# Graph layer pairs: host-transposed inputs, bursts across graphs, pairs written out

## The diff under test

The host hands over x and the adjacency transposed. The transposes on TensorE, their evictions on ScalarE and the copy of the adjacency into `adjt_all` by DMA are gone; GpSimd writes the bfloat16 adjacency into `adjt_all` from the loaded float32 one, in place of widening a bfloat16 copy to float32. Float32 adjacency and x have four buffers in place of two. A selection burst covers two consecutive tiles of the pair's 26, also across its two graphs, so a pair has 13 bursts and not 14, and one of them has a drain in place of two. All iterations are written out, without the loop and its `nop` instructions. The position tables are new, and steps lag up to seven iterations in place of five.

```diff
-SPAN, DEPTH = 40.0, 5
+SPAN, DEPTH = 40.0, 7
-    ("AT", 0, 0): 5.892, ("M", 0, 0): 14.208, ("XT", 0, 0): 18.330, ("M", 0, 1): 19.948, ("V", 0, 0): 20.480,
+    ("V", 0, 0): 23.066, ("SQ", 0, 0): 34.829, ("M", 0, 0): 36.132, ("V", 1, 0): 41.972, ("M", 0, 2): 43.701,
...
-            sp.dma_start(x_tok[0][:], x[0].rearrange("(h p) d -> p h d", p=P)).then_inc(x_ld[0], 16)
+            sp.dma_start(x_t[0][0:D, :], x_tr[0]).then_inc(x_ld[0], 16)
...
-            def adj_transpose(q, b, c, past):
-                empty(past)
-                pe.wait_ge(adj_ld[b], q(16, 16))
-                for half in range(H):
-                    for nh in range(H):
-                        o = pool_ps[:, c + half * N + nh * P:c + half * N + (nh + 1) * P]
-                        i = pe.transpose(o, adj_in[b][:, nh, half * P:(half + 1) * P], ident[:])
-                i.then_inc(filled, 1)
...
+            def select_tiles(q, d):
+                def one_group(b, i, u, at):
+                    rows, t = slice(PAT * u, PAT * (u + 1)), i % 2
+                    return pe.matmul(main_ps[:, at:at + N], tab_t[b][rows, i * P:(i + 1) * P],
+                                     onehot[i // 2][rows, t * N:(t + 1) * N], start=True, stop=True)
+                s0 = q(2 * SLOTS, 2 * d)
+                slots = [main_slot(s0), main_slot(s0 + 1)]
...
+                if some(n := folds_before(s0 - 1)):
+                    pe.wait_ge(folded, n)
+                if some(n := s0 - 1 - folds_before(s0 - 1)):
+                    pe.wait_ge(taken, n)
+                pair_of = [divmod(2 * d + n, SLOTS) for n in range(2)]
+                for b, i in pair_of:
+                    pe.wait_ge(emptied, through(later(pool_step(q, "M", b, i // 2), pool_step(q, "TP", b, i // 4))))
+                (b0, i0), (b1, i1) = pair_of
+                if b0 == b1:
+                    for b, i in pair_of:
+                        for u in range(GT):
+                            last = one_group(b, i, u, slots[u // 2] + u % 2 * BANK + i % 2 * N)
                 else:
-                    for u in (0, 1):
-                        one_group(u, NT - 1, slot(NT - 1) + u * BANK)
+                    for u in range(GT):
+                        b, i = pair_of[u // 2]
+                        one_group(b, i, u, slots[u // 2] + u % 2 * BANK)
                     pe.drain()
-                    for u in (2, 3):
-                        i = one_group(u, NT - 1, slot(NT - 1) + (u - 2) * BANK + N)
+                    for u in range(GT):
+                        b, i = pair_of[1 - u // 2]
+                        last = one_group(b, i, u, slots[1 - u // 2] + u % 2 * BANK + N)
...
-            def widen(q, b):
-                pool.wait_ge(emptied, through(pool_step(q, "AT", b)))
-                pool.tensor_tensor(adj_tf[:], adj_tb[b][:], zero[:].unsqueeze(2).to_broadcast([P, H, N]), ALU.add
-                                   ).then_inc(widened, 1)
+            def narrow(q, b):
+                pool.wait_ge(of_pair(adj_ld, q, b), q.j // 2 * 16 + 16)
+                pool.tensor_tensor(adj_of(q, b), of_pair(adj_f, q, b)[:],
+                                   zero[:].unsqueeze(2).to_broadcast([P, H, N]), ALU.add).then_inc(narrowed, 1)
...
-            for j in range(PAIRS[0], LOOP[0]):
-                pair(j)
-            with pe.Fori(LOOP[0], LOOP[-1] + 1) as j:
-                pair(j)
-            for j in range(LOOP[-1] + 1, PAIRS[-1] + 1):
+            for j in PAIRS:
                 pair(j)
```

More of the change, by code:

```diff
@@ L23 @@
 NG = NT * GT
-BURSTS = 7
+MATCHES = 7
+BURSTS = 13
 SLOTS = NT
@@ L63 @@
 BANK, OTHER_BANKS = 512, 2
-SPAN, DEPTH = 40.0, 5
+SPAN, DEPTH = 40.0, 7
 POOL_STEPS = {
[9 rows of a table removed]
[8 rows of a table added]
 }
 SELECT_STEPS = {
[L77 to L80, removed]
+    ("SELECT", 0, 0): 52.514, ("SELECT", 0, 1): 55.078, ("SELECT", 0, 2): 59.683, ("SELECT", 0, 3): 64.240,
+    ("SELECT", 0, 4): 67.212, ("SELECT", 0, 5): 68.687, ("SELECT", 0, 6): 70.381, ("SELECT", 0, 7): 74.025,
+    ("SELECT", 0, 8): 76.238, ("SELECT", 0, 9): 79.674, ("SELECT", 0, 10): 82.687, ("SELECT", 0, 11): 85.251,
+    ("SELECT", 0, 12): 89.612,
@@ L81 @@
 }
 ACT_STEPS = {
-    ("FIRST", 0, 0): 33.430, ("STD", 0, 0): 35.543, ("FIRST", 1, 0): 53.708, ("STD", 1, 0): 56.980,
-    ("LOG", 0, 0): 66.677, ("SQH", 0, 0): 84.825, ("NEW", 0, 0): 120.775, ("SQO", 0, 0): 170.312,
+    ("FIRST", 0, 0): 52.322, ("STD", 0, 0): 60.042, ("FIRST", 1, 0): 73.443, ("STD", 1, 0): 75.640,
+    ("LOG", 0, 0): 79.784, ("SQH", 0, 0): 105.547, ("NEW", 0, 0): 143.559, ("SQO", 0, 0): 194.749,
 }
 VECTOR_STEPS = {
-    ("TABLE", 0, 1): 16.677, ("TABLE", 0, 2): 18.031, ("TABLE", 0, 3): 19.929, ("TABLE", 0, 4): 20.772,
@@ L93 @@
[L93 to L96, removed]
+    ("TABLE", 0, 1): 37.260, ("TABLE", 0, 2): 40.078, ("TABLE", 0, 3): 44.427, ("TABLE", 0, 4): 55.073,
@@ new lines @@
+    ("TABLE", 1, 1): 62.355, ("TABLE", 1, 2): 64.003, ("TABLE", 1, 3): 65.692, ("TABLE", 1, 4): 66.756,
+    ("FOLD", 0, 1): 68.472, ("FOLD", 0, 2): 69.239, ("FOLD", 0, 3): 69.828, ("FOLD", 0, 4): 70.642,
+    ("FOLD", 0, 5): 71.487, ("FOLD", 0, 6): 71.993, ("FOLD", 0, 7): 72.132, ("FOLD", 0, 8): 72.134,
+    ("FOLD", 0, 9): 74.610, ("FOLD", 0, 10): 75.506, ("FOLD", 0, 11): 76.158, ("FOLD", 0, 12): 77.619,
+    ("EXT", 0, 0): 79.088, ("EXT", 0, 1): 80.757, ("FOLD", 1, 1): 84.149, ("FOLD", 1, 2): 87.366,
@@ L97 @@
+    ("FOLD", 1, 3): 87.765, ("FOLD", 1, 4): 91.289, ("FOLD", 1, 5): 91.964, ("FOLD", 1, 6): 93.043,
+    ("FOLD", 1, 7): 100.123, ("FOLD", 1, 8): 100.365, ("FOLD", 1, 9): 100.404, ("FOLD", 1, 10): 100.424,
+    ("FOLD", 1, 11): 101.280, ("FOLD", 1, 12): 101.511, ("EXT", 1, 0): 104.763, ("EXT", 1, 1): 106.298,
+    ("VARH", 0, 0): 123.104, ("CENTRE", 0, 0): 180.901, ("CENTRE", 0, 1): 199.076, ("VARO", 0, 0): 211.564,
 }
 GPSIMD_STEPS = {
-    ("WIDEN", 0, 0): 26.879, ("STAT", 0, 0): 47.446, ("WIDEN", 1, 0): 50.404, ("STAT", 0, 1): 50.891,
@@ L100 @@
[L100 to L104, removed]
+    ("NARROW", 0, 0): 0.439, ("NARROW", 1, 0): 28.226, ("STAT", 0, 0): 33.962, ("STAT", 0, 1): 56.137,
@@ L105 @@
+    ("STAT", 1, 0): 68.133, ("STAT", 1, 1): 69.951, ("RATT", 0, 0): 84.002, ("AMP", 0, 0): 92.114,
+    ("ATT", 0, 0): 95.030, ("YPART", 0, 0): 98.334, ("YH", 0, 0): 100.255, ("ROOTH", 0, 0): 110.074,
+    ("H", 0, 0): 113.955, ("M2R", 0, 0): 116.287, ("M2R", 0, 1): 118.617, ("RH", 0, 0): 126.049,
+    ("NARG", 0, 0): 127.497, ("PLUS", 0, 0): 145.829, ("MINUS", 0, 0): 147.292, ("ZPART", 0, 0): 163.630,
+    ("YO", 0, 0): 163.745, ("ROOTO", 0, 0): 196.228, ("OUT", 0, 0): 204.645,
 }
 SYNC_STEPS = {
-    ("LOAD_ADJ", 0, 0): 0.331, ("LOAD_X", 0, 0): 6.704, ("LOAD_ADJ", 1, 0): 25.340, ("KEEP_ADJ", 0, 0): 34.325,
@@ L108, with __init__ @@
-    ("LOAD_X", 1, 0): 37.712, ("KEEP_ADJ", 1, 0): 56.962, ("STORE", 0, 0): 168.923,
+    ("LOAD_X", 0, 0): 50.551, ("LOAD_ADJ", 0, 0): 52.325, ("LOAD_X", 1, 0): 56.584, ("LOAD_ADJ", 1, 0): 61.717,
+    ("STORE", 0, 0): 281.099,
 }
 PE_STEPS = POOL_STEPS | SELECT_STEPS
-LOOP = range(DEPTH + 1, NPAIR)
 PAIRS = range(0, NPAIR + DEPTH)
 class Pair:
-    def __init__(self, j, lag=0):
-        self.j, self.lag = j, lag
+    def __init__(self, j):
+        self.j = j
     def __call__(self, per, plus=0):
-        return self.j * per + (self.lag * per + plus)
+        return self.j * per + plus
@@ L125, in before @@
     def before(self):
[L127 to L151, removed]
+        return Pair(self.j - 1)
@@ L154, in due @@
 def due(place, j):
     full = sorted(place, key=lambda n: place[n] % SPAN)
-    return [(n, Pair(j, -int(place[n] // SPAN))) for n in full if exists(j, -int(place[n] // SPAN))]
-def pool_base(j):
-    return sum(len(due(POOL_STEPS, i)) for i in range(PAIRS[0], j))
-def pool_step(q, name, b=0, t=0):
[L167 to L176, removed]
@@ L179, in pool_places @@
[L179 to L191, removed]
+    return [(n, Pair(j - int(place[n] // SPAN))) for n in full if 0 <= j - int(place[n] // SPAN) < NPAIR]
@@ L194, in pool_place, with pool_steps @@
+def pool_steps():
+    steps = [(n, q.j) for j in PAIRS for n, q in due(POOL_STEPS, j)]
+    return {step: k for k, step in enumerate(steps)}
+POOL_STEP = pool_steps()
+def pool_step(q, name, b=0, t=0):
+    return POOL_STEP.get(((name, b, t), q.j), -1)
 def pool_place(q, n):
-    names = [m for m, _ in due(POOL_STEPS, q.j)]
-    bank, back = pool_places(q.j)[names.index(n)]
     k = pool_step(q, *n)
-    return k, bank * BANK, -1 if back < 0 else k + -back
+    return k, k % OTHER_BANKS * BANK, k - OTHER_BANKS
@@ L202, in first, with later, turned, through @@
+def later(a, b):
+    return max(a, b)
+def turned(q, b):
+    return max(pool_step(q, "TP", b, t) for t in range((NT + 3) // 4))
+def through(step):
+    return step + 1
+def stream(q, b, i):
+    return q(2 * SLOTS, b * SLOTS + i)
+def main_slot(s):
+    return s % 3 * 2 * BANK
+def folds_before(s):
+    return s - (s + SLOTS - 1) // SLOTS
+def burst_of(s):
+    return s // 2
```

(206 more changed lines are left out.)

37 lines of the change are left out of this document (8 added, 29 removed), and 15 rows, old and new, of the table POOL_STEPS.

## What the kernel has to compute

```python
h_mod = einsum('bnme,ed->bnmd', concat(h_i, h_j), W_pre) + b_pre
s1 = einsum('bnm,bnmd->bnd', adj, h_mod); s2 = einsum('bnm,bnmd->bnd', adj, h_mod * h_mod)
mean = s1 / deg; std = sqrt(relu(s2 / deg - mean * mean) + EPS)
mx = max(where(mask, h_mod, -NEG_BIG), axis=2); mn = min(where(mask, h_mod, NEG_BIG), axis=2)
m = concat([mean, mx, mn, std]); m_all = concat([m, m * log_deg / AVG, m * AVG / log_deg])
x = layernorm(x + concat([x, m_all]) @ W_post + b_post)
m = relu(relu(x @ W1 + b1) @ W2 + b2); msg = relu(adj @ m)
gi = msg @ W_ih.T + b_ih; gh = x @ W_hh.T + b_hh
r, z = sigmoid(i_r + h_r), sigmoid(i_z + h_z); n = tanh(i_n + r * h_n)
x = layernorm(x + (1 - z) * n + z * x)
```

## Baseline

| | |
|---|---|
| median of three runs | 738.45 us (738.11 to 738.99) |
| the profiled execution's own time | 739.39 us |
| its span | 737.6 us |
| busy TensorE, VectorE, ScalarE, GpSimd | 665.4, 607.0, 508.1, 394.5 us |
| share of the chain that ended last: TensorE, ScalarE, VectorE | 80%, 7%, 5% |
| mean granted TensorE clock | 0.963 |

### Profiler output for the unedited kernel

The page is one execution under the profiler, slowest core; times in us unless marked ns, Lnnn a source line. Parts: engine busy times, 40 slices in busy tenths (PEclk is TensorE's granted clock), DMA queues, the critical chain, the costliest instruction groups (busy, mean ns, idle before and its releaser), DMA issues.

```text
span 737.6 us, 18814 instructions
## 1 busy us (share of the span) xinstructions
PE 665.4 (90%) x6023; PEld 464.4 (63%) x6023; DVE 607.0 (82%) x685; ACT 508.1 (69%) x1008; POOL 394.5 (53%) x676
## 2 busy tenths in 40 slices
PE   4888999999999999999999999999999999999742
PEld 3565676767666676766666666766667676766521
DVE  3897988898889988888898989888988988889700
ACT  2654667777777778787777777787777777777411
POOL 0233536466664646566564646566564646666254
PEclk9997999999999999999999999999999999999955
DMA  3110001000102020100202020010202020010000
GB/s 95 41 30 22 27 20 33 5 1 16 45 1 59 1 58 1 41 16 0 57 0 57 0 57 0 20 37 0 57 0 57 0 56 1 4 35 3 15 8 14
DMA packets 33056, 18.25 MB, mean 25 GB/s; under 512 B 20472, under 2 KB 32890, under 8 KB 33018
## 3 DMA queue, kind: packets, MB, share of 16 engines
q1 hardware_dynamic: 31654, 17.46, 8.7%
q10 hardware_dynamic: 1364, 0.30, 0.2%
HBM read 11.46 MB, written 2.10 MB: 18 GB/s over the span
## 4 chain that ended last, share of the span: by engine, by line
PE 80%; ACT 7%; issue 5%; DVE 5%; POOL 1%; ACTq 1%; DMA 0%; POOLq 0%; SPq 0%; DVEq 0%
PE main_ps L533 31%; PE pool_ps L522 8%; PE pool_ps L511 7%; PE pool_ps L475 4%; PE pool_ps L625 4%; PE pool_ps L610 3%; PE pool_ps L572 3%; DVE ext L921 3%; PE pool_ps L574 3%; PE pool_ps L573 3%; PE pool_ps L465 3%; PE pool_ps L589 2%; PE pool_ps L596 2%; ACT L824 2%; PE pool_ps L487 1%
## 5 line engine op out<-in xcount | busy, mean ns | idle before, releaser
L921 DVE TENSOR_TENSOR ext<-main_ps,ext 128x1024 f32<-128x1024 f32 x384 | 469.7, 1223 | 73.4 <-PE main_ps L533 45.7
L533 PE MATMUL main_ps<-onehot,tab_t 32*128 32x256 f32 x3328 | 268.2, 406 | 14.3 <-DVE ext L921 5.9
L533 PEld LDWEIGHTS main_ps<-onehot,tab_t 32*128 32x128 f32 x3328 | 159.8, 185 | 91.5 <-issue 56.2
L761 ACT ACTIVATE onehot<-pool_ps,mbias 128x512 f32<-128x512 f32 x224 | 146.8, 656 | 47.0 <-PE pool_ps L522 46.6
L522 PE MATMUL pool_ps<-adj_tb,match 128*128 128x256 bf16 x448 | 88.7, 280 | 10.3 <-ACT onehot L761 7.3
L700 ACT ACTIVATE tab_t<-pool_ps 128x512 f32<-128x512 f32 (+1 forms) x128 | 66.1, 516 | 32.3 <-PE pool_ps L511 28.3
L933 DVE TENSOR_TENSOR table<-table,c_val 128x104 f32<-128x104 f32 (+3 forms) x128 | 73.0, 570 | 11.5 <-ACT c_val L700 9.2
L511 PE MATMUL pool_ps<-ident,table 128*128 128x128 f32 x416 | 73.0, 291 | 4.9 <-ACT adj_tb L700 4.7
L1077 POOL TENSOR_SCALAR deg_m<-sums 128x2 f32<-128x2 f32 x32 | 7.3, 228 | 118.3 <-ACT sums L714 117.0
L522 PEld LDWEIGHTS pool_ps<-adj_tb,match 128*128 128x128 bf16 x448 | 31.3, 98 | 62.2 <-ACT onehot L761 22.0
L511 PEld LDWEIGHTS pool_ps<-ident,table 128*128 128x128 f32 x416 | 48.1, 144 | 24.4 <-ACT adj_tb L700 8.3
(11 more groups left out here) (137 smaller groups left out, 1140.7 us busy)
## 6 DMA issues: line engine op xcount, KB each, us to landing
adj_in<-in_adj SPq DMA_DIRECT2D x32, 256.0 KB, 2.8
adjt_all<-adj_tb SPq DMA_DIRECT2D x32, 128.0 KB, 2.1
x_tok<-in_x SPq DMA_DIRECT2D x32, 64.0 KB, 2.3
out<-y_out SPq DMA_DIRECT2D x16, 128.0 KB, 2.0
match<-in_match SPq DMA_DIRECT2D x1, 448.0 KB, 4.1
w_ext<-in_w_post ACTq DMA_DIRECT2D x2, 48.0 KB
w_ms<-in_w_post ACTq DMA_DIRECT2D x2, 48.0 KB
ident<-in_ident SPq DMA_DIRECT2D x1, 64.0 KB
```

Of the source, the lines that this page charges most:

```text
L533: return pe.matmul(main_ps[:, at:at + N], tab_t[b][rows, t * P:(t + 1) * P], onehot[d][rows, (t % 2) * N:(t % 2 + 1) * N], start=True, sto ...
L761: act.activation(onehot[d][:, 0:n], pool_ps[:, c:c + n], ACT.Relu, bias=mbias[:]).then_inc(emptied, 1)
L921: dve.tensor_tensor(ext[b][:], main_ps[:, c:c + 2 * BANK], ext[b][:], ALU.max).then_inc(folded, 1)
```

## A guess before measuring

The prediction took TensorE to bound the kernel: 3.5 us of its work goes per pair, of which 2.4 us shortens the pair, and 16 pairs give 38 us. So 738 - 38 = 700 us, range 684 to 717.

## Timing with the edit

New time over old: 0.9598, so faster.

| | before | after |
|---|---|---|
| median | 738.72 us (738.11 to 739.54, 4 runs) | 708.27 us (707.13 to 712.66, 4 runs) |
| ratio after to before, 95% interval | | 0.9598, [0.9565, 0.9632] |
| profiled execution, its span | 739.39, 737.6 us | 707.14, 705.2 us |
| busy TensorE, VectorE, ScalarE, GpSimd | 665.4, 607.0, 508.1, 394.5 us | 623.3, 595.4, 474.8, 371.8 us |
| chain: TensorE, VectorE, ScalarE | 80%, 5%, 7% | 66%, 22%, 5% |

What follows compares the result with a forecast made beforehand.

Steps and rivals of the forecast that it cites:

- TensorE bounds the kernel: Steady stretch before: TensorE busy 95.45 of 100 us, VectorE 89.36; per 41.97 us pair, about 40.1 and 37.5 us.
- writing out the loop gives nothing by itself: Main loop: no gain expected, since the written-out pairs ahead of it ran at the same pace.
- 3.5 us of TensorE work goes per pair: Adjacency transposes 1.3 us, x transposes 0.8 us, bursts 1.4 us; TensorE alone would then allow about 38.5 us per pair.
- forecast at 39.6 us: Length of one pair of graphs after the change, from 41.97 us: a saving of 2.4 us.
- 1.3 and 0.8 us: TensorE time per pair lost with the adjacency transposes and those of x, both taken to lie on the path.
- the 1.42 us of the estimate: Selection: the one burst replacing two half bursts costs what one half burst costs, 1.42 us, so 1.4 us goes.
- VectorE becomes nearly co-critical: Pair after: VectorE keeps 37.5 us, with 24 folds of 1223 ns; both engines were not expected to be full.
- 1.1 us of the 3.5 us comes back for it: Pair after: 39.6 us was taken, not the 38.5 us TensorE alone would allow; three main slots leave one fold of slack.
- one pass less through the two small banks removes short waits: Two small PSUM banks: one pass less removes short waits; no size given.
- the start may gain a few us: Start of the run: a few us possible, since products wait for a load and not for transposes.
- the tail keeps its chain: End of the run: about 44 us behind the last fold, with its chain unchanged.
- 38 were forecast: All pairs together: 16 pairs at 2.4 us saved each give 38 us.

## Afterwards

### Why the prediction was nearly right

The main cause of the 30.4 us is TensorE work that went: 2.85 us per pair of graphs, of which 1.40 us reached the pair's length (41.97 to 40.57 us), 20 us over the run. It is shown by putting such work back: twelve transposes of 1.33 us lengthened a pair by 1.30 us and took the kernel to 726.15 us, and cutting the burst across graphs in two cost 0.77 us of TensorE's time and lengthened a pair by 0.76. The remaining 12.6 us of the 32.4 us between the profiled spans lie at the start and the end, and only a part of them has a reason that the traces show.

- That TensorE bounds the kernel, and VectorE does not: right for the kernel before. With folds of half the columns its pairs stayed at 41.97 to 42.02 us.
- That writing out the loop gives nothing by itself: right. The kernel before with its loop written out took 739.44 us, ratio 1.0008, [0.9993, 1.0024].
- That 3.5 us of TensorE work goes per pair: too large, since 2.85 us went. This is the larger part of the error in a pair's length, which was forecast at 39.6 us and came out 0.97 us longer. Transposes were taken at their busy time, 1.3 and 0.8 us, but busy time counts the end of each group's last matmul, which overlaps with the next group's first. From start to start they held 1.00 and 0.56 us. The bursts together lost 1.29 us, not 1.4; of them, the burst across graphs held 1.47 us and not the 1.42 us of the estimate.
- That VectorE becomes nearly co-critical, and that 1.1 us of the 3.5 us comes back for it: the size was about 0.3 us too small, and naming VectorE alone was wrong. About 1.4 us came back. VectorE's folds hold 0.45 us in the changed kernel, by its run with half folds (40.12 us per pair). ScalarE, which the prediction did not name here, holds more: in the new order the 1.28 us load of the sigmoid's table stands between the gate product and the emptying of its PSUM bank, and TensorE waits for that bank. With the sigmoid and its load left out a pair fell by 1.08 us, to 39.49 us. In the old order the load was just as long, but TensorE had other work until that bank was empty. Yet the old order had a stop of 0.46 us behind another table load, that of the tanh, so how much of the 1.08 us is new is not shown.
- That one pass less through the two small banks removes short waits: four passes went, two of the adjacency and two of x. The two waits at the adjacency's transposes, 0.33 us each, went with them, but longer ones came in other places, and TensorE's printed idle time rose from 1.35 to 2.09 us per pair.
- That the start may gain a few us and the tail keeps its chain: both were left out of the sum, and together they were worth 12.6 us. The message product of the first pair comes 5.2 us earlier, the distance between those of the last two pairs is 5.2 us shorter, and what follows is 2.2 us shorter. The tail behind the last fold did not keep its length: it took 43.7 us before (from 693.92 us) and 40.1 us after (from 665.09 us). The 2.2 us are the clock: the last pair's gate products took 4.65 us before, from 718.82 us, at a granted clock of 0.50, the level of 1.2 GHz, and 2.45 us after, from 688.60 us, at 1.00. Of the 5.2 us in the last distance, 3.8 us lie between the last but one message and the end of the last fold (8.99 us before, where five folds in a row stand on the chain, and 5.16 us after). Folds did hold the end of the kernel before: with half folds the distance between its last two messages fell from 30.5 to 27.3 us. That the new order of steps is what took them out of the way was not tested. No run isolated the start. Part of it is likely the clock as well: from 60 to 70 us TensorE's granted clock was 0.55 before, most of it at the level of 1.2 GHz, after TensorE had waited 1.94 us for a fold at 58.40 us; after, it was 1.00 there. In the kernel before with half folds the clock stayed at 1.00 up to 110 us, and its first message came at 89.59 us in place of 98.33 us, though the shorter folds have a share in that.

So 708 us came out, 8 us above the forecast of 700 us: the pairs gave 20 us where 38 were forecast, and the start and the end gave 12.6 us that the sum had put at nothing. That the total came so near is in part luck, since two errors of opposite sign met.

The Trainium skill, ScalarE: Activation LUTs, "Table sets: the hidden batching unit", advises to batch activations by table set, since each change of set costs a load. The trace agrees that every change costs one, 1283 ns each; it adds that a load can stand in another engine's way: leaving out the one behind the gate product shortened a pair by 1.08 us.

What is not settled: the new order was never run without the other parts, so its own share, good or bad, is known only by the two waits measured in it: VectorE's folds and the sigmoid's table load.

### What to carry to other kernels

When an engine that sets the pace loses work, price that work from start to start in its timeline, not by busy time, and then look for the next wait on every engine that hands buffers back, not only on the second busiest. A table load between a product and the emptying of its bank is such a wait: give the engine that needs the bank other work until then, as the old order did here, or place the load ahead of the product, which was not tried. Follow one step that each round does once, and account for start, rounds and end apart; a total that fits can hide two errors.

### What the runs showed of the hardware

Two half bursts issued back to back, with a drain inside each, took 2.31 us, where a half burst alone took 1.42 us in the kernel before: row groups of the second half ran beside those of the first. Straight-line code for all sixteen pairs ran at the loop's pace, with 41.92 us per pair beside 41.97 us. The same gate products of the last pair took 4.65 us at a granted clock of 0.50 and 2.45 us at 1.00. A table load took 1283 ns on ScalarE, and where it stood ahead of the emptying of a bank that TensorE needed next, TensorE stood still for 0.81 us.
